# Rotated keys in the place of their own parts, with the rounding on GpSimd

**Profile.** The page is one execution under the profiler, slowest core; times in us unless marked ns, Lnnn a source line. Parts: engine busy times, 40 slices in busy tenths (PEclk is TensorE's granted clock), DMA queues, the critical chain, the costliest instruction groups (busy, mean ns, idle before and its releaser), DMA issues. The chain is left out here.

```text
span 1005.6 us, 16998 instructions
## 1 busy us (share of the span) xinstructions
PE 919.8 (91%) x6009; PEld 851.0 (85%) x6009; DVE 731.8 (73%) x1463; ACT 614.0 (61%) x1002; POOL 333.2 (33%) x259
## 2 busy tenths in 40 slices
PE   5999999999999999999999999999999999988400
PEld 4999998999989999999999999999998998956300
DVE  6466668676787677777786777867778777756787
ACT  3366657666676677666686666766667667644200
POOL 3453552233443223443323443323344324500000
PEclk9999999999999999999999999999999999999655
DMA  9679648564545645555455655755654575692000
GB/s 280 143 124 183 128 85 170 96 108 82 115 80 102 117 68 111 100 108 99 79 104 101 106 96 87 114 96 101 88 114 79 116 155 91 80 267 83 0 0 6
DMA packets 272708, 107.13 MB, mean 107 GB/s; under 512 B 219248, under 2 KB 264048, under 8 KB 272624
## 3 DMA queue, kind: packets, MB, share of 16 engines
q1 hardware_dynamic: 272624, 106.06, 54.9%
HBM read 54.45 MB, written 0.19 MB: 54 GB/s over the span
## 5 line engine op out<-in xcount | busy, mean ns | idle before, releaser
L1021 POOL TENSOR_TENSOR rc<-rc,rs 128x512 f32<-128x512 f32 x112 | 133.8, 1194 | 338.0 <-DVE rs L1137 338.0
L531 PE MATMUL p_kv<-wv_hi,ct_hi 128*128 128x256 f32 x784 | 222.0, 283 | 0.0
L533 PE MATMUL p_kv<-wv_hi,ct_lo 128*128 128x256 f32 x784 | 222.0, 283 | 0.0
L532 PE MATMUL p_kv<-wv_lo,ct_hi 128*128 128x256 f32 x784 | 221.9, 283 | 0.0
L1025 POOL TENSOR_TENSOR kt_lo<-rc,kt_hi 128x512 fp32r<-128x512 f32 x112 | 159.7, 1426 | 164.2 <-ACT kt_hi L799 164.2
L1153 DVE SCALAR_TENSOR_TENSOR planes<-scores,planes 128x896 f16<-128x896 f32 x112 | 128.1, 1143 | 111.8 <-ACT planes L826 110.2
L531 PE MATMUL p_kv<-ct_hi,wk_hi 128*128 128x512 f32 x448 | 164.0, 366 | 6.4 <-DVE ct_lo L1105 6.2
L532 PE MATMUL p_kv<-ct_lo,wk_hi 128*128 128x512 f32 x448 | 163.4, 365 | 0.0
L533 PE MATMUL p_kv<-ct_hi,wk_lo 128*128 128x512 f32 x448 | 163.2, 364 | 0.0
L1169 DVE CUSTOM_DVE_ANT_0 scores<-p_s,mask_sb,n_run 128x896 f32<-128x896 f32 x112 | 128.4, 1146 | 41.1 <-PE p_s L533 38.9
L531 PEld LDWEIGHTS p_kv<-wv_hi,ct_hi 128*128 128x128 f32 x784 | 150.3, 192 | 0.0
(11 more groups left out here) (181 smaller groups left out, 1690.8 us busy)
## 6 DMA issues: line engine op xcount, KB each, us to landing
ctx_raw<-in_ctxT SPq DMA_DIRECT2D x49, 256.0 KB, 6.8
stage<-in_wq SPq DMA_DIRECT2D x16, 512.0 KB, 6.8
fac_all<-fac_row SPq DMA_DIRECT2D x55, 128.0 KB, 4.6
turned<-planes SPq DMA_TRANSPOSE x224, 3.0
cos_sb<-in_cosT SPq DMA_DIRECT2D x7, 448.0 KB, 4.0
sin_sb<-in_sinT SPq DMA_DIRECT2D x7, 448.0 KB, 4.7
mask_sb<-in_mask SPq DMA_DIRECT2D x14, 224.0 KB, 3.8
stage<-in_wk SPq DMA_DIRECT2D x4, 512.0 KB, 5.2
```

The costliest lines, as they stand in the source:

```text
L531: nc.tensor.matmul(out, w_hi, x_hi, start=start, stop=False)
L532: nc.tensor.matmul(out, w_hi, x_lo, start=False, stop=False)
L533: return nc.tensor.matmul(out, w_lo, x_hi, start=False, stop=stop)
L1021: nc.gpsimd.tensor_tensor(rc[:, f], rc[:, f], rs[:, f], ALU.add).then_inc(k_rotated, 1)
```

**Timings so far.**

| What | us |
|---|---|
| median of 3 runs (lowest, highest) | 1008.31 (1007.52, 1008.56) |
| the profiled execution, its own time | 1007.76 |
| span of its trace | 1005.6 |
| TensorE matmul busy | 919.8 (91%) |
| VectorE busy | 731.8 (73%) |
| ScalarE busy | 614.0 (61%) |
| GpSimd busy | 333.2 (33%) |

**Task.**

```python
k = (key @ wk).reshape(bs, sk, HKV, DK)          # 6272 rows, 8 key heads of 128
k = apply_rope(k, curr_seq_pos + jnp.arange(sk)) # [x1*cos - x2*sin, x2*cos + x1*sin]
scores = jnp.einsum('bhqd,bhkd->bhqk', q, k) / scale   # 32 query heads, 4 to a key head
attn = jax.nn.softmax(scores + m[:, None, :, :], axis=-1)
out = jnp.einsum('bhqk,bhkd->bhqd', attn, v)
```

**Modification.** Rotation inside the key buffers, rounding by GpSimd.

`rs` and `rc` become two-head tiles that lie over `kt_hi` and `kt_lo`: the sine products are written where the rounded keys will stand, and the cosine products where the remainders will. GpSimd adds in place, copies the sum (rounding it) into `kt_hi`, over the sine products, and subtracts in place to leave `kt_lo`. ScalarE's rounding of keys is gone from its program. VectorE's wait for `kt_lo` of two pieces earlier becomes a wait for the scores that last read the same head's keys.

```diff
-        rc = place("rc", [P, BK], F32, R_ROPE + 4 * 3 * BK)
-        rs = place("rs", [P, BK], F32, R_ROPE + 4 * 4 * BK)
+        rs = place("rs", [P, 2, BK], F32, R_KT)
+        rc = place("rc", [P, 2, BK], F32, R_KT + 4 * 2 * BK)
...
-        def act_k_hi(act, b, g, i):
-            u = UNITS * b + g
-            act.wait_ge(k_rotated, 4 * u + i + 1)
-            f = key_piece(i)
-            nc.scalar.activation(kt_hi[:, i // 2, f], rc[:, f], ACT.Copy).then_inc(k_hi_ready, 1)
... (and its calls in the start and in act_slot)
             def rotate(b, g, i):
...
-                nc.gpsimd.tensor_tensor(rc[:, f], rc[:, f], rs[:, f], ALU.add
+                nc.gpsimd.tensor_tensor(rc[:, i // 2, f], rc[:, i // 2, f], rs[:, i // 2, f], ALU.add
                                         ).then_inc(k_rotated, 1)
                 pool.wait_ge(k_rotated, 4 * u + i + 1)
+                nc.gpsimd.tensor_copy(kt_hi[:, i // 2, f], rc[:, i // 2, f]).then_inc(k_hi_ready, 1)
                 pool.wait_ge(k_hi_ready, 4 * u + i + 1)
-                nc.gpsimd.tensor_tensor(kt_lo[:, i // 2, f], rc[:, f], kt_hi[:, i // 2, f].bitcast(F32),
+                nc.gpsimd.tensor_tensor(kt_lo[:, i // 2, f], rc[:, i // 2, f], kt_hi[:, i // 2, f].bitcast(F32),
                                         ALU.subtract).then_inc(k_lo_ready, 1)
...
             def k_rope(b, g, i):
...
-                need(dve, k_lo_ready, 4 * u + i - 1)
+                need(dve, scores_ready, 2 * (2 * (u - 1) + i // 2) + 2)
...
-                nc.vector.tensor_tensor(rc[:, f], src[:, 0:n], cos_sb[:, f], ALU.mult)
-                nc.vector.tensor_tensor(rs[0:HALF, f], src[HALF:P, 0:n], sin_sb[HALF:P, f], ALU.mult)
-                nc.vector.tensor_tensor(rs[HALF:P, f], src[0:HALF, 0:n], sin_sb[0:HALF, f], ALU.mult)\
+                nc.vector.tensor_tensor(rc[:, i // 2, f], src[:, 0:n], cos_sb[:, f], ALU.mult)
+                nc.vector.tensor_tensor(rs[0:HALF, i // 2, f], src[HALF:P, 0:n], sin_sb[HALF:P, f], ALU.mult)
+                nc.vector.tensor_tensor(rs[HALF:P, i // 2, f], src[0:HALF, 0:n], sin_sb[0:HALF, f], ALU.mult)\
                     .then_inc(k_products, 1)
```

More of the change, by code:

```diff
@@ L869, in _ @@
             w_hi(1)
-            for i in range(3):
-                act_k_hi(act, 0, 0, i)
             q_hi(0)
-            act_k_hi(act, 0, 0, 3)
             q_hi(1)
@@ L877, in act_slot @@
                 h = 2 * (UNITS * b + g) + s
[L879 to L883, removed]
                 def split_ctx(at, *tiles):
@@ L899, in act_slot @@
                 if s == 0:
-                    if prev:
-                        act_k_hi(act, b, g, 3)
                     act_v_hi(act, b, g, 0)
@@ L916, in act_slot @@
                 else:
-                    keys(0)
-                    keys(1)
                     if start and h + 2 < HKV:
@@ L926, in act_slot @@
                     act_pt(act, h, 0)
-                    keys(2)
                     if last and g == 1:
```

**Estimate beforehand.** TensorE was taken as the bound; 1.3 us of matmul idle for certain, up to 7.2, less up to about a microsecond at the start, was taken as 2.3 us net, giving 1006.0 us, between 1002.5 and 1010.0.

**Outcome.** New time over old: 0.9901, so faster.

| | us |
|---|---|
| before, median of 4 runs (lowest, highest) | 1008.32 (1007.52, 1008.56) |
| after, median of 4 runs (lowest, highest) | 998.18 (997.77, 998.50) |
| ratio, 95% interval | 0.9901 (0.9883 to 0.9918) |

The kernel became 10.1 us faster.

A forecast was written before the change was run, and what follows sets the result against it.

The forecast's parts named there:

- TensorE bounds the stretch: Steady part: TensorE busy 119.75 of 120 us, so a shorter key chain counts only where TensorE waits for kt_lo.
- the chain of GpSimd gets about 1.2 us shorter: Key chain for head 0 of the next unit: ends at least 1.2 us earlier, and TensorE's kt_lo waits go.
- two idles of GpSimd: GpSimd's key chain: idles of 2.83 us for ScalarE and 0.70 us, 3.53 us a unit, both removed.
- bounded the two copies at 2.30: Added GpSimd copies: at most 2.30 us, bounded by same-shape additions of 1.29 and 1.01 us.
- A copy at twice an addition: GpSimd rival: copies 4.6 us a unit, chain 1.07 us later, up to 30 us lost, 1038 us; slower overall 0.16.
- The microsecond taken off for the start: Start, with GpSimd's chain on the path: copies may exceed ScalarE's short waits, losing up to about a microsecond.
- the matmuls themselves lose 1.3 us: TensorE waiting for kt_lo: most of the wait hides behind running matmuls; 1.3 us of matmul idle won for certain.
- Up to 7.2 us if the late weight loads cost more than they show: TensorE's weight loads wait for kt_lo 24 times, 7.2 us in all: the upper limit of the gain.
- ScalarE's freed time is off it too: ScalarE, freed of rounding keys: its saved time is off the path, like VectorE's 28.5 us of kt_lo waits.

**Why the gain was forecast at a quarter of its size.**

**The main cause.** The rounding moved from ScalarE's queue into GpSimd's own, and that makes the whole gain. With only that moved and the old buffers and VectorE's old wait kept, the kernel took 998.7 us, against 998.2 for the whole change. With only the buffers and the wait changed it took 1006.3 us.

The move acts in two ways. The remainder kt_lo is ready earlier at the six block changes: the steps of TensorE there are 3.0 us shorter. And ScalarE no longer stands for GpSimd's rotated piece, which it did for 122.0 us in 58 waits over the run, with the work for the softmax behind it in program order. That such standing costs time is shown by two kernels with the short GpSimd chain that both give ScalarE its 64 us of work back. The one in which it also waits for the keys took 1003.1 us, the one in which it does not 996.3 us. With ScalarE standing, TensorE also waited out at the next context split about half of what it had won at kt_lo: 119.2 us from block to block, against 119.4 before the change and 118.6 after. What the old standing had cost was not measured by itself, as the wait put back is not quite the old one. At the places that depend on ScalarE the steps are 4.0 us shorter (2.3 at the split of the next context, 1.7 at the rounded softmax weights pt_hi), and about 1.0 us of the 4.0 also comes when VectorE's wait alone is freed.

**Right: TensorE bounds the stretch, and the chain of GpSimd gets about 1.2 us shorter.** The forecast took away two idles of GpSimd, together 3.53 us a unit, and bounded the two copies at 2.30, from the additions of the same shapes. The chain took 8.81 us before and 7.58 after, 1.23 less. The copies take 0.93 us (512 columns) and 0.82 (384) in the mean, within the bounds, though more than on ScalarE (0.62 and 0.52). A copy at twice an addition, the rival that would have given 1038 us, did not happen. That the result met the bound so closely is partly luck: in the unit shown the copies took 1.86 us together, the second addition grew from 1.01 to 1.87, and the first subtraction shrank from 2.00 to 1.30. The microsecond taken off for the start did not come; the start was 0.2 us shorter.

**Wrong in size: "the matmuls themselves lose 1.3 us" by waiting for kt_lo.** That was the idle time that the trace shows ahead of the matmuls. Their ends are modelled, and an idle gap is counted from the modelled end of the matmul before it. The next can begin ahead of that end: after the change one starts 0.24 us behind the start of a matmul that is drawn 0.40 us long. The step from start to start tells the loss: 0.62 us where 0.24 is normal, and 0.28 where 0.17 is. That is 0.5 us at each of six block changes, 3.0 in all. "Up to 7.2 us if the late weight loads cost more than they show" was the right doubt, and it was then weighed too low. In an ordinary unit the late weight load did cost nothing: the matmul behind it started 0.23 us after its predecessor (502.06 - 501.83, before), the normal step. The Trainium skill warns of the busy column, in Perfetto Trace Analysis, section Identifying the Most-Contended Engine: matmul busy time is not a good measure of how close TensorE is to its limit, because pipelined matmuls look smaller in the trace, and the busy share of weight loads is a better one. The rows agree: in one stretch of 120 us matmul busy rose by 0.2% (119.75 to 120.00), the busy time of weight loads by 1.2% (112.56 to 113.94), and the matmuls started by 1.0% (796 to 804).

**Wrong: "ScalarE's freed time is off it too", that is, off the path.** The forecast put this term at nothing and gave no row for it. The list of TensorE's waits in the steady part has no ScalarE, but that list names the last releaser and shows little idle. ScalarE feeds VectorE: before, VectorE waited 110.2 us for ScalarE's planes, the softmax weights as 16-bit parts, and 71.1 after. At a block change the split of the next context stands behind these, on both engines, and TensorE waits for it: 2.3 us over six block changes, with idle shown at only one of them. In the last block the weighted sums waited for ScalarE's pt_hi directly, in a step of 1.56 us (0.17 after). The forecast saw GpSimd idle for ScalarE's rounding (2.83 and 0.70 us a unit), counted that as a loss of the key chain, and never asked what stood behind the rounding in ScalarE's own queue.

**Not forecast: 2.5 us behind the last unit.** TensorE's idle ahead of the spread of the softmax sums fell from 3.7 to 1.1 us. By the traces it waits there for VectorE, which stands for a mask load first (10.1 us before, 7.6 after). That load was issued 9.5 us earlier (880.58 to 871.06), while TensorE comes to the place 7.4 us earlier; it is behind the transposes of ScalarE's planes in the DMA queue, which moved by 9.5 us too (868.15 to 858.68). No run tests this chain. With the shorter idle, TensorE's granted clock stayed high in the matmuls that follow. The next windows show it (us, busy PE, PEld, DVE, ACT, POOL, PEclk, DMA, GB/s). Before:

```profile
895.00:900.00 5.00, 4.77 (x14) 2.71 (x15) 4.70 (x7) 0.39 (x2) 0.00 (x0) 0.66 1.06 258
```

After, for the same work and then for a later stretch in which TensorE had waited 2.1 us for the output weights:

```profile
885.00:890.00 5.00, 4.74 (x19) 2.63 (x20) 4.69 (x7) 0.39 (x2) 0.00 (x0) 1.00 1.12 269
...
898.00:903.00 5.00, 4.71 (x14) 3.71 (x15) 4.19 (x4) 5.00 (x4) 0.00 (x0) 0.66 0.59 221
```

A clock of 0.66 over such a window is a mixture of 1.2 and 2.4 GHz. In the first of these windows a 512-column matmul of the masked layer's weights takes a step of 0.85 us; the same matmul in the second, at the higher level, takes 0.43. This part also moves without the rounding: with only the buffers and VectorE's wait changed, 1.8 us of the 2.3 us by which that trace is shorter lie there. So how much of these 2.5 us is owed to ScalarE stays open.

**What to carry to other kernels.**

An engine that is far from busy can still cost time, when an instruction that waits stands in its queue ahead of work that others need: ask what stands behind a wait, and not only who is waiting. On a TensorE that shows no idle, compare steps from start to start with the normal step of the shape, at the places where one stage changes into the next; that is where much of the lost time was. When two waits are removed at once, do not just add their costs: with one of them left in place, TensorE waited there for part of what the other had given back. A slower engine may well take over a step when it owns the steps on both sides of it, since its waits for the other engine go with it (3.53 us a unit here).

**What the runs showed of the hardware.**

GpSimd's time for the same instruction has two values. The copy of 512 columns takes 0.61 us, or 1.35 when it begins while VectorE runs the operation that writes the low planes (a scalar_tensor_tensor with both inputs in SBUF); the copy of 384 columns takes 0.51 or 1.25, the addition of 384 columns 1.0 or 1.86. The timelines of GpSimd and VectorE after, at one such meeting:

```profile
282.31 1.30 POOL L1003 TENSOR_TENSOR rc<-rc,rs 128x512 f32<-128x512 f32 x1 [13.67 <-DVE rs L1121]
283.67 1.35 POOL L1006 CAST kt_hi<-rc 128x512 fp32r<-128x512 f32 x1
```

```profile
283.34 1.22 DVE L1137 SCALAR_TENSOR_TENSOR planes<-scores,planes 128x896 f16<-128x896 f32 x1
```

The copy starts at 283.67 while VectorE's operation runs until 284.56, and ends at 285.02, 0.46 us behind it. The addition before it ran already when VectorE began, and kept its 1.30 us, while VectorE's operation took 1.22 us where it takes 1.09 undisturbed. The Trainium skill describes this in SBUF — State Buffer, section Who interferes with whom: VectorE with both inputs in SBUF and GpSimd's reads hold a shared port by turns, the later one waits. The trace agrees for the later one on GpSimd's side (0.74 us more). It did not matter here: no wait of TensorE for kt_lo is left in the trace after.
